# Softmax stages: VectorE's small steps laid between its large ones, and the context's sum and product on GpSimd

## The edit

VectorE's functions of a softmax batch are cut into pieces, and `iteration` lays them before, between and behind the two maxima of a group. The sum and the product of the context go to GpSimd as its own `back_context`, the reciprocal stays on VectorE as `denominators`; the context of the last batch stays on VectorE whole. The indices of the best experts are compared as integers, without the cast to `topf`. `base` has one row a batch, so that `place_of` waits for nothing of its own. The semaphores of the experts' loads are shared by the two mixtures (to stay within their number). ScalarE's copy of a batch's first half of products waits for the context of the batch before.

```
             def back_y(ph, b):        # also back_stats, back_aggr: back_add in three pieces
...
             def denominators(ph, b):
                 ve.wait_ge(ph["pv_out"], ph["n"] * (2 * B) + 2 * b + 2)
...
+                nc.vector.reciprocal(rden[:, :, :], pv_sb[:, :, :, HD]).then_inc(ph["rden_in"], 1)
...
             def iteration(ph, b, place=4, last=False, turn=0):
                 for g in range(S):
+                    soft = ph["soft"]
+                    ahead = None if last and g + 1 == S else (b, g + 1) if g + 1 < S else (b + 1, 0)
+                    if soft and g == 0 and place > 1:
+                        back_y(ph, b - 2)
+                    if soft and g == 3 and place > 1:
+                        choose_top(ph, b - 2)
+                    if soft and g == 2 and place > 0:
+                        denominators(ph, b - 1)
+                    if ahead:
+                        maxima_far(ph, *ahead)
+                    if soft and g == 0 and place > 1:
+                        back_stats(ph, b - 2)
+                    if soft and g == 3 and place > 1:
+                        choose_index(ph, b - 2)
+                    if ahead:
+                        maxima_near(ph, *ahead)
+                    if soft and g == 0 and place > 1:
+                        back_aggr(ph, b - 2)
+                    if soft and g == 1 and place > 1:
+                        x_step(ph, b - 2)
+                    if soft and g == 3 and place > 1:
+                        choose_mark(ph, b - 2)
...
+                    if soft and g == 3 and place > 1:
+                        choose_sum(ph, b - 2)
                     if soft and g == 0 and place > 2:
                         place_of(ph, b - 3)
...
         @block.gpsimd
+            def back_context(ph, b):
+                gp.wait_ge(ph["pv_out"], ph["n"] * (2 * B) + 2 * b + 2)
+                if b:
+                    gp.wait_ge(ph["cx_in"], ph["n"] * B + b)
+                    gp.wait_ge(ph["filled"], fill_no(ph, b - 1, "b1") + 1)
+                nc.gpsimd.tensor_tensor(num[:, :, :, :], pv_sb[:, :, :, 0:HD], pv_sb[:, :, :, HD + 1:VC], ALU.add)\
+                    .then_inc(ph["num_in"], 1)
+                gp.wait_ge(ph["num_in"], b + 1)
+                gp.wait_ge(ph["rden_in"], b + 1)
+                nc.gpsimd.tensor_tensor(cx[:, :, :].rearrange("p t (h d) -> p t h d", h=H), num[:, :, :, :],
+                                        rden[:, :, :].unsqueeze(3).to_broadcast([P, T, H, HD]), ALU.mult)\
+                    .then_inc(ph["cx_in"], 1)
...
             def pv_read(ph, b, hf):
-                if not ph["soft"] and hf == 0 and not (isinstance(b, int) and b == 0):
+                if hf == 0 and not (isinstance(b, int) and b == 0):
                     sc.wait_ge(ph["cx_in"], ph["n"] * B + b)
```

More of the change, by code:

```diff
@@ L92, in build @@
         at_slot = sb("at_slot", [P, T, 2, E])
-        base = sb("base", [P, E])
+        base = sb("base", [P, B + 1, E])
         cnt = sb("cnt", [P, E])
@@ L1081, in maxima, with maxima_near @@
                                         AX.XY, ALU.max, negate=True).then_inc(ph["negm_in"], 1)
+            def maxima_near(ph, b, g):
+                if not ph["soft"]:
+                    return
                 ve.wait_ge(ph["scored"], 2 * (b * S + g) + 2)
@@ L1116, in back_add, with is_last, denominators, back_y @@
             def back_add(ph, b):
-                last = ph["soft"] and isinstance(b, int) and b == B - 1
-                if last:
+                if ph["soft"]:
+                    back_y(ph, b)
+                    back_stats(ph, b)
+                    back_aggr(ph, b)
+                    return
+                ve.wait_ge(ph["filled"], fill_no(ph, b, "b3") + 1)
+                c = Chain(ve, ph["cv_back"], b * ph["back_links"])
+                c.n = ph["back_links"] - 2
+                nc.vector.tensor_tensor(x_all[:, b, :, :], mx[:, 0:T * P].rearrange("p (t d) -> p t d", t=T),
+                                        x_all[:, b, :, :], ALU.add).then_inc(ph["emptied"], 1)
+                ve.wait_ge(ph["emptied"], fill_no(ph, b, "b3") + 1)
+                for t in range(T):
+                    ins = nc.vector.bn_stats(st2[:, t, :], x_all[:, bass.ds(b, 1), t, :].rearrange("p a d -> p (a d)"))
+                c.link(ins)
+                apart(ve)
+                for t in range(T):
+                    ins = nc.vector.bn_aggr(mv2[:, t, :], st2[:, t, :])
+                c.link(ins)
+                nc.vector.tensor_copy(mv[:, bass.ds(T * b, T), :], mv2[:, :, :]).then_inc(phases[2]["stats"], 1)
+            def is_last(b):
+                return isinstance(b, int) and b == B - 1
+            def denominators(ph, b):
+                ve.wait_ge(ph["pv_out"], ph["n"] * (2 * B) + 2 * b + 2)
+                if not (isinstance(b, int) and b == 0):
+                    ve.wait_ge(ph["cx_in"], ph["n"] * B + b)
+                nc.vector.reciprocal(rden[:, :, :], pv_sb[:, :, :, HD]).then_inc(ph["rden_in"], 1)
+            def back_y(ph, b):
+                if is_last(b):
                     ve.wait_ge(last_ctx, of_last(ph, 3))
@@ L1220, in iteration @@
                 for g in range(S):
-                    if g + 1 < S:
-                        maxima(ph, b, g + 1)
-                    elif not last:
-                        maxima(ph, b + 1, 0)
-                    if g == (0 if ph["soft"] else 2) and place > 1:
-                        back_add(ph, b - 2)
-                    if ph["soft"] and g == 1 and place > 1:
-                        x_step(ph, b - 2)
-                    if ph["soft"] and g == 3 and place > 1:
-                        choose(ph, b - 2)
-                    if g == 2 and place > 0:
+                    soft = ph["soft"]
[20 more added lines that the diff above has]
+                        choose_mark(ph, b - 2)
+                    if not soft and g == 2 and place > 1:
+                        back_add(ph, b - 2)
+                    if not soft and g == 2 and place > 0:
                         back_context(ph, b - 1)
-                    if not ph["soft"]:
+                    if not soft:
                         p_low(ph, b, g, (turn + g) % 3)
@@ L1284, in experts @@
                 ve.wait_ge(consts, 3)
+                ve.wait_ge(ph["emptied"], fill_no(ph, B - 1, "rank") + 1)
                 def tables():
[L1287 removed]
+                    c.link(nc.vector.scalar_tensor_tensor(cnt[:, :], iota_e[:, :], -float(CAP), base[:, B, :], ALU.mult,
                                                           ALU.add))
@@ L1493, in iteration @@
                         back_rstd(ph, b - 2)
+                    if ph["soft"] and g == 1 and place > 0:
+                        back_context(ph, b - 1)
                     if ph["soft"] and g == 1 and place > 2:
```

101 lines of the change are left out of this document (47 added, 54 removed).

## The computation

```
x = x + 0.5 * ffn(layernorm(x));  x = x + linear_attention(layernorm(x));  x = x + 0.5 * ffn(layernorm(x))

ffn(x):                                   # both calls have the same weights
  h = layernorm(x); q, k, v = h @ wq, h @ wk, h @ wv          # 16 heads of 8
  p = softmax(causal(q k^T) / sqrt(8))
  x = x + (p @ v) @ wo + bo
  h = layernorm(x); s = h @ gate_w                            # 8 experts
  best two experts a token, softmax over their two scores
  return x + sum over the two of prob * (silu(h w1[e]) * (h w2[e])) w3[e]
```

## Where the time went without the edit

| | us |
|---|---|
| median of 3 runs (lowest, highest) | 1300.97 (1299.47, 1308.64) |
| profiled execution, whole | 1304.77 |
| its span, first to last instruction | 1303.0 |
| busy: VectorE / TensorE / ScalarE / GpSimd | 1052.0 / 1014.6 / 810.4 / 549.0 |

### Profiler output for the unedited kernel

How to read it: one execution, slowest core, us unless ns; L and a number is a source line. 1 busy time by engine, 2 the same in 40 slices (tenths; PEclk the granted TensorE clock), 3 DMA queues, 4 the chain that set the end, 5 groups by cost and what they waited for, 6 DMA issues and landing times.

```text
span 1303.0 us, 33801 instructions
## 1 busy us (share of the span) xinstructions
PE 1014.6 (78%) x11644; PEld 747.3 (57%) x11644; DVE 1052.0 (81%) x2291; ACT 810.4 (62%) x1282; POOL 549.0 (42%) x802
## 2 busy tenths in 40 slices
PE   3799888888837998467888868998888888479980
PEld 2576666666625666345455546676666666356650
DVE  5689999999977887675588866899999999768876
ACT  2679877777734555355565647687876877445550
POOL 4303446555663666311033340024555565736660
PEclk9999999999968999666898979899999999689995
DMA  3674233224202332343122206201110110023226
GB/s 107 216 218 127 83 103 115 89 83 147 76 29 77 86 88 67 114 137 102 51 64 65 66 1 196 63 28 42 51 43 31 49 46 16 32 77 87 89 65 200
DMA packets 146339, 111.57 MB, mean 86 GB/s; under 512 B 15664, under 2 KB 140848, under 8 KB 146224
## 3 DMA queue, kind: packets, MB, share of 16 engines
q1 hardware_dynamic: 124080, 78.70, 21.0%
q0 software_dynamic: 9088, 18.76, 4.0%
q10 hardware_dynamic: 13056, 12.59, 2.8%
HBM read 43.49 MB, written 59.82 MB: 79 GB/s over the span
## 4 chain that ended last, share of the span: by engine, by line
DVE 35%; issue 21%; PE 17%; ACT 13%; POOL 7%; DMA 3%; ACTq 2%; DVEq 1%; POOLq 0%; SPq 0%
DVE negm L1079 8%; POOL ys L1507 4%; DVE negm L1083 3%; DVE p_lo L1342 3%; ACT pf L926 2%; DVE pf L1349 2%; DVE p_lo L1091 2%; PE banks L453 2%; DVE x_all L1046 2%; ACT p_hi L788 2%; PE banks L449 2%; ACT xn L715 1%; PE banks L488 1%; PE banks L491 1%; DVE p_lo L1095 1%
## 5 line engine op out<-in xcount | busy, mean ns | idle before, releaser
L771 ACT ACTIVATE pf<-banks 128x1536 f32<-128x1536 f32 x128 | 185.8, 1451 | 111.2 <-PE banks L475 109.7
L1091 DVE TENSOR_TENSOR p_lo<-pf,p_hi 128x1536 f16<-128x1536 f32 x128 | 223.9, 1749 | 1.8 <-ACT p_hi L788 1.3
L1507 POOL DMA_INDIRECT ys<-y_out,dest x156 | 149.7, 960 | 117.3 <-ACT y_out L932 92.3
L788 ACT CAST p_hi<-pf 128x1536 f16<-128x1536 f32 x128 | 188.6, 1474 | 2.0
L1455 POOL DMA_INDIRECT xs<-n_all,slot x128 | 164.0, 1281 | 55.3 <-issue 37.8
L1484 POOL TENSOR_SCALAR rs<-mv 128x2 f32<-128x2 f32 x32 | 47.4, 1481 | 326.1 <-DVE mv L1153 269.9
L1079 DVE TENSOR_REDUCE negm<-banks 128x4 f16<-128x1024 f32 x128 | 155.9, 1218 | 19.9 <-PE banks L453 10.6
L475 PEld LDWEIGHTS banks<-ident,negm 128*128 128x128 f16 x1536 | 120.8, 99 | 80.8 <-issue 6.8
L475 PE MATMUL banks<-ident,negm 128*128 128x128 f16 x1536 | 151.6, 222 | 0.0
L468 PE MATMUL banks<-qst,kst 96*128 96x512 f16 x384 | 149.8, 390 | 2.0 <-ACT pf L771 2.0
L453 PE MATMUL banks<-kst,qst 96*128 96x128 f16 x1536 | 129.5, 220 | 0.0
(11 more groups left out here) (211 smaller groups left out, 2465.2 us busy)
## 6 DMA issues: line engine op xcount, KB each, us to landing
xs<-zeros SPq DMA_DIRECT2D x128, 130.0 KB
qk_d<-p_hi ACTq DMA_DIRECT2D x48, 256.0 KB, 2.2
x_nats<-xs SPq DMA_DIRECT2D x78, 130.0 KB
qst<-qk_d SPq DMA_DIRECT2D x192, 48.0 KB
kst<-qk_d SPq DMA_DIRECT2D x48, 192.0 KB
pf<-ys SPq DMA_DIRECT2D x32, 256.0 KB, 3.2
v_hl<-v_all SPq DMA_DIRECT2D x48, 136.0 KB
qk_d<-p_lo SPq DMA_DIRECT2D x96, 64.0 KB, 1.7
```

Of the source, the lines that this page charges most:

```text
L771: nc.scalar.activation(pf[:, g % 2, :, :, :].rearrange(flat), banks_t[:, :, :].rearrange("p a b -> p (a b)"), ACT.Exp, scale=HD ** -0.5).t ...
L788: nc.scalar.copy(p_hi[:, g % 2, :, :, :].rearrange(flat), pf[:, g % 2, :, :, :].rearrange(flat))\
L1091: nc.vector.tensor_tensor(lo, pf[:, g % 2, :, :, :].rearrange(flat), hi, ALU.subtract)\
L1507: nc.gpsimd.indirect_dma_start(ys, bass.IndirectOffsetOnAxis(ap=dest[:, t % YB, h:h + 1], axis=0), y_out[:, t % YB, h, :], None).then_inc( ...
```

## Expected

The prediction took a TensorE and ScalarE ring of 17.41 us an iteration, against 19.03, as the bound. Saving 18.8 us in each of two stages brought 1304.77 to 1267.2, less 3.8 for the median: 1263 us, range 1255 to 1282.

## On the chip

Run time went down by 3.0%.

The changed kernel's median is 1264.66 us (four runs, 1262.23 to 1268.13) against 1303.38 us for the kernel before (four runs beside it): ratio **0.9702**, 95% interval 0.9657 to 0.9747. The forecast was 1263 us. The profiled execution took 1268.13 us, where the one of before took 1304.77.

The account below looks back on a forecast made before the run.

Parts of the forecast that it names:

- What bounds: Softmax loops: after the change the TensorE and ScalarE ring, not VectorE, sets the period at 17.41 us; chance 0.69.
- The ring: Ordered TensorE and ScalarE work from one back_turn to the next, seven legs summing to 17.41 us against 19.03 before.
- VectorE's own sum: VectorE's need per softmax iteration after the change: 16.8 to 17.2 us, from 17.74 busy less 0.82 context and 0.1 cast.
- About 0.4 will show up as VectorE waiting: Of some 2 us taken from VectorE per iteration, about 0.4 becomes VectorE idle time under the ring.
- The reciprocal does not wait: VectorE's 0.35 us reciprocal, moved ahead of two maxima (1.73 us), was to find `pv_sb` already written.
- GpSimd's price: Context's sum and product on GpSimd: estimated 0.67 us per operation, bounds 0.41 and 2.13, off the path.
- The lock: GpSimd's sum waits for `p_lo` to end, nothing charged to VectorE; rival with `p_lo` held up: 1277 or 1292 us, chance 0.08.
- The sum of the gain: Both softmax stages: 18.8 us saved in each, 37.6 in all, nothing counted elsewhere.
- The slower rival: GpSimd's late context stops TensorE at back_turn, past 4.9 us less 0.15; at 3.5 us an operation 1320 us; chance 0.05.
- The parts: VectorE savings by edit: context 0.82 us, cast about 0.1, the places' 0.34 wait counted among gaps between small steps.

Follow-up runs that it names:

- e1: Changed kernel with the context's sum and product put back on VectorE; ratio 0.9761 to the kernel before, spacing of `y` 17.59 / 17.61 us.
- e2: Changed kernel with VectorE's small steps standing together again, context still on GpSimd; ratio 0.9747 to the kernel before, spacing 17.59 / 17.61 us.
- e11: Changed kernel with only the places' edit undone, so the two additions wait again; ratio 0.9734 to the kernel before, spacing 17.59 / 17.61 us.
- e4: Changed kernel with ScalarE's two `y_hat` operations moved from between `h2t` and `gates` to one group later; 1246.61 us, ratio 0.9595.
- e8: e4 with ScalarE's two `n2` operations moved ahead of their group's exponential; 1229.17 us, ratio 0.9453, spacing 16.20 / 16.20 to 16.27 us.
- e9: e8 with the context's sum and product back on VectorE; 1240.54 us, ratio 0.9542, spacing 16.80 / 16.80 us.

## Afterwards

### Why the prediction was right, and where it was not

- **What bounds: right.** The ring through TensorE and ScalarE decides; three runs that put work back on VectorE (e1, e2, e11) and one that took work off the ring (e4) show it.
- **The ring: mis-sized by 0.18.** Measured 17.59 against 17.41. By legs, 7.09 (turn to the end of `values`), 3.23, 2.22, 0.12, 0.48, 4.40 and 0.05: the misses are the handoffs between the engines, 0.05 from `rank` to the exponential, 0.07 from `n2` to `h2`, 0.06 from `h2` to `h2t`.
- **VectorE's own sum: wrong.** Given as 16.8 to 17.2, it is at most 16.2 with the context on GpSimd (the spacing of e8) and 16.8 with it on VectorE (e9). The step counted idle time only; a broken dependency also gives back the overlap of some 0.09 us at each neighbour, as the places show (0.71 to 0.15, for 0.34 of idle time). "About 0.4 will show up as VectorE waiting" became 0.84 at `choose_top`, 0.32 at the reciprocal and 0.23 at a `p_lo`. The forecast did not suffer, as this engine was not the bound. "The reciprocal does not wait" was wrong by 0.32.
- **GpSimd's price: right.** 0.66 and 0.63 us against 0.67.
- **The lock: nothing here, but not as told.** The sum was to wait for the end of a `p_lo`; it waits for `pv_sb` instead, and no `p_lo` passed 1.8 us (at most 1.787, 1.759 in the earlier trace rows). The Trainium skill's SBUF — State Buffer, section Who interferes with whom, says that the ports VectorE and GpSimd share are an exclusive lock, and that the order of issue decides who blocks. In the run with five sums one sum grew by 1.57 us beside a `p_lo` and the longest `p_lo` by 0.30 (five of 128 passed 1.8), which agrees. Elsewhere, too, the direction that the rows of before could not show is there, in single places: with `y_hat` moved and the steps together, a `p_lo` that started at 1008.30, within GpSimd's product (1008.18 to 1008.81), took 2.13 us. The Trainium skill's Perfetto Trace Analysis, section Optimizing Scalar/DVE Operations, warns that moving operations between these engines may not help. Here it did not, in the changed kernel; but the cause was the ring and not the port, since the same move gives 0.60 us in a steady interval once the ring is shorter.
- **The sum of the gain: near, partly by cancellation.** The two loops' 26 intervals gave 33.2 us (16.4 and 16.8), not 37.6: the ring is 0.18 longer, and the first three intervals of the first stage are still 17.85 to 17.98. The profiled runs differ by 36.6; the other 3.5 lie outside the 26 intervals, where the prediction counted nothing, and no run shows what gave them. That the forecast of 1263 came within 2 us is in this part luck.
- **The slower rival: the mechanism exists, its price was too low.** A context of 5.94 us should have given 17.41 + 5.94 - 4.75 = 18.6; it gave 18.9 to 19.0 where TensorE's clock stayed at 1.00 behind the wait, and 20.5 where it fell to 0.50. The price had no term for the clock, which is 1.5 us.
- **The parts: the smallest edit was underrated.** The prediction priced the context (0.82 us) and the cast (0.1) and let the places go in with the gaps. Made alone, the places' edit earned 13 us of some 36 (1288.25 against 1301.27).

### What to carry to other kernels

When two limits are close, price a change against the next limit and not by the work that it removes: any two of the three edits here (with the small rest of the change, which was in every run but that of the places alone) carry VectorE below the ring, so undoing one costs nothing, and the next gain lay in the order of ScalarE's queue. Go through the ring leg by leg and ask of each instruction whether the ring needs it just there; two ScalarE moves found that way gave nearly as much again as the whole change (35 us after 39). A late operand can cost more than its lateness, where TensorE's clock falls behind the wait. Two small instructions linked by a wait cost their idle time and the overlap that they lose.

### What the runs showed of the hardware

- On VectorE two additions of 16 and 8 elements took 0.71 us up to the next start with a wait between them and one behind, and 0.15 without.
- GpSimd's sum and product of two float32 inputs, 128x256, took 0.655 to 0.687 and 0.63 us, 1.6 and 1.5 times VectorE's 0.41 and 0.42; beside a `p_lo` one sum took 2.24.
- In the run with five sums TensorE waited 1.9 to 3.0 us ahead of each of 30 back_turns; behind 21 of these waits its granted clock was 0.50, behind four it stayed at 1.00, and an iteration took mostly 20.5 us in the first case and 18.9 to 19.0 in the second.
- A `p_lo` of 1.75 us took 2.13 where it started during GpSimd's product of two float32 inputs.
